# Attention phase of a four-layer kernel: from a loop over turns to one unrolled pipeline with an own order of steps on each engine

## Chip, cores and metric

The kernel runs on one core of one Trainium2 chip. The metric is the device time in microseconds (us) of one execution; several executions are timed and their median is told. Durations of single instructions come from one profiled execution.

## What is computed

Four layers follow each other on an activation of 8 sequences x 512 tokens x 128 features: a Mamba layer (phase "a"), a feed-forward layer with FP4-rounded operands (phase "b"), a causal attention with 16 heads of 8 features (phase "c"), and two layers of local attention with feed-forward parts (phase "d"). Each gets the layer norm of the sum so far. The change touches phase c alone:

```python
qkv = hidden_states @ w_attn.T + b_attn
q, k, v = jnp.split(qkv, 3, axis=-1)
q, k, v = (split(q), split(k), split(v))            # 16 heads of 8 features
w = jnp.einsum('bhnd,bhmd->bhnm', q, k) * jax.lax.rsqrt(float(D))
w = jnp.where(mask > 0, w, NEG)                     # causal
w = jax.nn.softmax(w, axis=-1)
attn = jnp.einsum('bhnm,bhmd->bhnd', w, v)
return attn @ w_proj.T + b_proj                     # and x = x + this
```

## The kernel before

The engines run their own programs and meet at semaphores. `attention_phase` works sequence by sequence. For one sequence of 512 tokens (4 tiles of 128):

- VectorE takes the statistics (`stats`, lines 95 and 99) and normalises (`normalise`, line 1094); TensorE transposes (`turn_x`, line 1360) and projects q and k (`project`, line 1365); ScalarE copies them out of PSUM with the bias (`take_qk`, line 1173).
- GpSimd splits q and k into three bfloat16 parts (`split_high` and `split_low`, lines 1309 to 1318). SyncE's queue stacks the parts by DMA into the operands `QS` and `KS` of the scores, so that one bfloat16 product gives the float32 one (`stack`, lines 1246 to 1258). A sequence needs 38 such DMAs, 19 for heads 0 to 7 (low half) and 19 for heads 8 to 15 (high half). QS and KS are there twice, for even and odd sequences.
- `scores` (lines 1393 and 1395) makes each head's scores with queries on the partitions: four products of 512, 384, 128 and 256 columns, and after each a 128-column product that adds the causal mask. They serve the maximum alone: VectorE reduces them (`maxima`, line 1103), the maxima of four heads are transposed (`turn_max`, line 1408), negated and split (`split_max`, lines 1110 and 1112), and written into rows of QS by two DMAs (`max_row`, line 1266).
- `shifted` (line 1421) makes the scores again, keys on the partitions, less the maximum; ScalarE takes the exponential (`exponentials`, line 1192), GpSimd clears what is above the diagonal (`keep_past`, lines 1298 and 1300), and `values` (line 1435) multiplies by the values and a column of ones, four heads at a time.
- `take_out`, `turn_back` and `divide` bring the result back to tokens on the partitions and divide by the sum; `turn_o` and `turned_out` transpose it; `out` (lines 1463 and 1464) projects, one product of 128 columns and one of a single row for the bias at each tile; `project_v` (lines 1370 and 1371) is built the same way. `add` (line 1134) adds to x, `next_stats` and `next_ln` (lines 1324 and 1328) normalise for phase d.

What sets the order: each engine has a function `turn` that goes through the 16 heads of a sequence in steps. In step s it makes the scores of head s, and other work at fixed steps: the shifted scores of head s - 9 (`LAG`), the values 14 and 15 steps behind, the next sequence's transposes at step 2 to 4 and its stacking at steps 7 to 13 (`STACK`), and the end of the sequence before. The turns of sequences 1 to 6 are a loop of three passes with two turns each; sequence 0, sequence 7 and a turn that only finishes are written out. PSUM has 8 banks, each with a fixed use: 0 to 2 for scores, 3 to 5 for shifted scores, 6 for values, 7 for the rest. The three banks of one head's scores are used again by the next head's.

```python
for s in range(H1):
    if now:
        scores(i, n, s, after)
    ...
    if head := behind(i, n, s, LAG, now, before):
        shifted(*head)
```

Phase a is written in another manner already: `pipeline` (line 128) walks a table of steps for each engine (`A_TENSOR_ORDER` and so on), where every step has a lag in sequences, for all sequences and without a loop. Phases a, b and d are the same in both kernels.

## Time and profile before

| | us |
|---|---|
| median of 3 runs | 1775.49 |
| lowest and highest | 1774.13, 1777.73 |
| the profiled execution | 1771.86 |
| its span in the trace | 1769.7 |
| work before and behind the span | 2.2 |

Phase c lies between 526 and 1027 us of the span. A page of the profile gives the busy time of each engine (PE is TensorE's matmuls, PEld its weight loads, DVE is VectorE, ACT is ScalarE, POOL is GpSimd, SPq SyncE's queue), the chain of waits and groups of instructions by line. One float32 product appears as two matmul records. A busy TensorE is not one at its peak.

### The profile page before, as it was taken

How to read it: one execution, taken by the hardware profiler on the slowest of the kernel's cores; microseconds unless marked ns; L12 is line 12 of the kernel's file. 1: busy time of each engine (PE TensorE's matmuls, PEld its weight loads, DVE VectorE, ACT ScalarE, POOL GpSimd, SP SyncE). 2: the span in 40 equal slices, each digit the busy share in tenths (PEclk: the TensorE clock that was granted, in tenths of full speed). 3: DMA queues.
4: the chain of work that ended last, by engine and by line, in shares of the span. 5: the costliest groups of instructions: out<-in, count | busy, mean ns of one | idle time of the engine just before them, and what ended most of it. 6: DMA issues, size and time to landing. Idle time of an engine off the chain costs nothing. (4 is left out here: it accounts for less than half of the span.)

```text
span 1769.7 us, 40724 instructions
## 1 busy us (share of the span) xinstructions
PE 1382.8 (78%) x15493; PEld 936.7 (53%) x15545; DVE 1208.5 (68%) x3052; ACT 886.6 (50%) x1607; POOL 1034.8 (58%) x1046
## 2 busy tenths in 40 slices
PE   2787887255541588888889848999999999999997
PEld 1566566133331245555455426666666666666664
DVE  2988886788874566666667345777777777777753
ACT  3665663223320155455455525566666666666652
POOL 4888784244444233444443367777777777777760
PEclk9898999577775699899999969999999999999999
DMA  3000000000000011111010010000000000000000
GB/s 102 1 1 1 1 1 1 0 0 0 0 1 22 27 34 32 40 38 32 26 32 28 2 79 5 5 5 5 6 5 5 5 5 5 11 11 11 11 11 22
DMA packets 34792, 27.85 MB, mean 16 GB/s; under 512 B 15026, under 2 KB 32627, under 8 KB 34611
## 3 DMA queue, kind: packets, MB, share of 16 engines
q1 hardware_dynamic: 34610, 25.34, 4.6%
q8 instruction: 126, 2.06, 0.5%
q14 instruction: 56, 0.45, 0.1%
HBM read 8.02 MB, written 2.10 MB: 6 GB/s over the span
## 5 line engine op out<-in xcount | busy, mean ns | idle before, releaser
L1103 DVE TENSOR_REDUCE c_mx<-banks 128x1 f32<-128x512 f32 (+3 forms) x512 | 214.1, 482 | 148.4 <-PE banks L1395 148.2
L1192 ACT ACTIVATE c_pt<-banks 128x512 f32<-128x512 f32 (+1 forms) x384 | 173.0, 529 | 148.8 <-PE banks L1421 114.4
L1797 POOL TENSOR_TENSOR d_ss<-d_ss,mhalf 128x16 f32<-128x16 f32 x64 | 187.7, 2932 | 5.3
L1298 POOL TENSOR_SCALAR_AFFINE_SELECT c_pt<-c_pt 128x384 f32<-128x384 f32 x128 | 67.0, 523 | 193.1 <-ACT c_pt L1192 192.5
L1802 POOL TENSOR_TENSOR d_qa<-d_qa,d_qb 128x1024 f32<-128x1024 f32 x64 | 150.6, 2363 | 0.0
L1393 PE MATMUL banks<-c_ks,c_qs 128*128 128x128 bf16 (+3 forms) x488 | 120.8, 319 | 25.7 <-DVE c_mx L1103 10.0
L1989 PE MATMUL banks<-d_wq,d_ht 128*128 128x512 f32 x256 | 126.8, 620 | 16.3 <-DVE d_qb L1678 10.0
L1395 PE MATMUL banks<-masks_sb 128*128 128x128 bf16 x512 | 99.3, 232 | 38.4 <-DMA c_ks<-in_ones 29.2
L431 POOL TENSOR_TENSOR a_yh<-a_yh,a_tp 128x511 f32<-128x511 f32 (+2 forms) x96 | 116.6, 1220 | 19.1 <-ACT a_tp L483 13.9
L1808 POOL TENSOR_TENSOR d_qn<-d_qa,d_ss 128x1024 f32<-128x1024 f32 x64 | 121.8, 1904 | 2.3
L1393 PEld LDWEIGHTS banks<-c_ks,c_qs 128*128 128x128 bf16 x512 | 52.6, 103 | 125.9 <-DVE c_mx L1103 38.4
L1874 ACT ACTIVATE d_sq<-banks 128x1024 f32<-128x1024 f32 x64 | 65.6, 1025 | 101.4 <-PE banks L1989 101.4
L1689 DVE TENSOR_REDUCE d_ss<-d_sq 128x16 f32<-128x1024 f32 x64 | 77.6, 1214 | 45.5 <-ACT d_sq L1874 45.5
L1421 PE MATMUL banks<-c_qs,c_ks 128*128 128x256 bf16 (+3 forms) x484 | 89.8, 302 | 7.3 <-DMA c_qs<-c_mhl 4.5
L2121 PE MATMUL banks<-d_va,d_pt 64*64 64x65 f32 x2048 | 86.2, 222 | 10.4 <-PE banks L2126 5.6
L1435 PE MATMUL banks<-c_pt,c_va 128*32 128x512 f32 (+3 forms) x1024 | 82.1, 439 | 8.6 <-POOL c_pt L1300 8.0
L2121 PEld LDWEIGHTS banks<-d_va,d_pt 64*64 64x64 f32 x2048 | 72.1, 134 | 31.1 <-PE banks L2126 14.5
L1700 DVE TENSOR_REDUCE d_mx<-banks 128x8 f32<-128x1024 f32 x64 | 75.3, 1219 | 13.9 <-PE banks L2063 13.6
L2126 PE MATMUL banks<-d_va,d_pt 64*64 64x65 f32 x1024 | 84.7, 223 | 0.0
L1918 ACT ACTIVATE d_pt<-banks 128x1024 f32<-128x1024 f32 (+2 forms) x80 | 64.6, 849 | 28.0 <-PE banks L2100 27.9
L1989 PEld LDWEIGHTS banks<-d_wq,d_ht 128*128 128x128 f32 x256 | 46.0, 195 | 60.8 <-issue 50.5
L953 PE MATMUL banks<-consts_sb,b_xw 128*128 128x128 f32 x32 | 8.9, 434 | 88.0 <-POOL b_xw L867 79.7
(287 smaller groups left out, 4096.0 us busy)
## 6 DMA issues: line engine op xcount, KB each, us to landing
c_qs<-c_part SPq DMA_DIRECT2D x96, 64.0 KB
c_ks<-c_part SPq DMA_DIRECT2D x192, 32.0 KB
out<-x SPq DMA_DIRECT2D x8, 256.0 KB, 2.6
d_hs<-y SPq DMA_DIRECT2D x64, 31.8 KB
d_w<-in_d_w SPq DMA_DIRECT2D x2, 857.0 KB, 8.1
d_wq<-in_d_wq SPq DMA_DIRECT2D x2, 832.0 KB, 6.1
c_qs<-c_mhl SPq DMA_DIRECT2D x64, 4.0 KB
d_hs<-y SPq DMA_DIRECT2D x48, 0.2 KB
```

The costliest lines, as they stand in the source:

```text
L431: done = p.tensor_tensor(YH[:, b, d:L], YH[:, b, d:L], TP[:, b, d - 1, 0:L - d], ALU.add)
L1103: last = v.tensor_reduce(MX[:, h // QUAD, h % 2, h % QUAD // 2, t:t + 1], banks[:, b, at:at + (t + 1) * P], AX.X, ALU.max)
L1192: a.activation(PT[h % (2 * QUAD)][:, at:at + n], banks[:, 3 + b, 0:n], ACT.Exp)\
L1393: pe.matmul(banks[:, b, at:at + (t + 1) * P], QS[n][:, h // 2, t * P:(t + 1) * P], KS[n][:, h, 0:(t + 1) * P], start=True, stop=False)
L1395: last = pe.matmul(banks[:, b, at + t * P:at + (t + 1) * P], identb, over_q, start=False, stop=True)
L1421: last = pe.matmul(banks[:, 3 + b, at:at + c], KS[n][:, h, t * P:(t + 1) * P], QS[n][:, h // 2, t * P:L], start=True, stop=True)
L1797: p.tensor_tensor(SS[:, 2, t, :], SS[:, 1, t, :], g["mhalf"][:, 0:2 * H2], ALU.pow)\
L1802: p.tensor_tensor(QA[:, t % 2, :], QA[:, t % 2, :], QB[:, t % 2, :], ALU.add)\
L1808: p.tensor_tensor(heads(QN[:, t, :], 2 * H2), heads(QA[:, t % 2, :], 2 * H2), bc(SS[:, 2, t, :], HD2), ALU.mult).then_inc(qk_ready[t].sem, 1)
L1989: last = pe.matmul(banks[:, at + c, :], HT[:, t * P:(t + 1) * P], wqkv(i, c))
L2121: return pe.matmul(place(h, qs), PT[low, t, h, qs], VA[low, t, h, :], start=start, stop=True, skip_group_check=not start)
L2126: return pe.matmul(place(h, qs), PT[high, t, h, low], VA[high, t, h, :], start=start, stop=True, skip_group_check=not start)
```

## The change

- The loop of turns goes. Each engine gets a table (`C_TENSOR_ORDER` with 80 steps, `C_VECTOR_ORDER`, `C_SCALAR_ORDER`, `C_POOL_ORDER`, `C_SYNC_ORDER`), and `pipeline` writes out 10 turns for 8 sequences. A step of lag 0 is of the newest sequence, lag 1 and 2 of the two before it. `C_BANK` gives each step its PSUM bank, so that a bank serves scores, shifted scores and other work by turns. `Count` gives the semaphore value that a step stands for.
- Heads go in pairs: `scores` has 3 steps for each pair, `maxima` reduces both heads with one instruction for each tile (32 instead of 64 reductions for a sequence), `shifted` has 5 steps for each pair with 512 columns each, `exponentials` takes 512 elements each (40 instead of 48).
- The bias of the values is no longer added in `project_v` (4 products less); it goes through the output projection once, in the set-up, and is added with that projection's bias to x (`BV`, `CB`, `offset` on GpSimd), so that `out` loses its 4 bias products too.
- `normalise` moves from VectorE (4 instructions) to GpSimd (2 instructions).
- The set-up stands ahead of all work: all clears and the 8 DMAs of `ones_rows`, and only then the first step.
- Between the parts of a stacking SyncE waits for the landing of the part before.

Cut to what matters (most of the diff is tables and the waits for single steps):

```diff
-LAG, TURN_MAX, VALUE, TAKE, TURN_BACK = 9, 5, 14, 16, 17
...
-STATS, NORMALISE, TURN, PROJECT, VALUES = 0, 2, 3, 4, 12
...
+C_TENSOR_ORDER = [(2, "shifted", 27), (1, "scores", 6), (2, "turn_back", 0), (2, "shifted", 26),
...
+C_SYNC_ORDER = [(1, "stack", 5), (1, "max_row", 0), (0, "stack", 0), (1, "max_row", 1), (0, "stack", 1),
+                (0, "stack", 2), (1, "max_row", 2), (0, "stack", 3), (1, "max_row", 3), (0, "stack", 4)]
+C_BANK = {("shifted", 27): 5, ("scores", 6): 0, ("turn_back", 0): 6, ("shifted", 26): 2, ("shifted", 25): 7,
...
+class Count:
...
+    def __init__(self, sem, order, name, count):
+        lags = [lag for lag, *step in order]
+        done = [(n - lag, *k) for n in range(count + max(lags)) for lag, step, *k in order
+                if step == name and 0 <= n - lag < count]
+        self.sem, self.value = sem, {step: n + 1 for n, step in enumerate(done)}
+
+    def at(self, i, *k):
+
...
+    stacked = [Step(sem("c_stacked%d" % j), n) for j, n in enumerate((160, 96, 48) * 2)]
...
             v.tensor_scalar(VEC[:, 0:1], VEC[:, 0:1], HD1 ** -0.5, None, ALU.mult).then_inc(set_v, 1)
+            v.tensor_scalar(BV[:], ones, VEC[:, 2:3], None, ALU.mult).then_inc(set_v, 1)
             v.memset(VA[0][:], 1.0).then_inc(set_v, 1)
             v.memset(QS[0][:], 0.0).then_inc(set_v, 1)
             v.memset(KS[0][:], 0.0).then_inc(set_v, 1)
+            v.wait_ge(set_c, 1)
+            v.tensor_copy(CB[:], banks[:, 7, 0:D]).then_inc(set_v, 1)
...
+            def maxima(i, k):
+                pair, piece = divmod(k, 3)
+                at, q = C_BANK["scores", k], pair // 2
...
+                if piece == 0:
+                    last = v.tensor_reduce(to(3), banks[:, at:at + 2, :], AX.X, ALU.max)
+                elif piece == 1:
+                    v.tensor_reduce(to(2), banks[:, at:at + 2, 0:3 * P], AX.X, ALU.max)
+                    last = v.tensor_reduce(to(0), banks[:, at:at + 2, 3 * P:4 * P], AX.X, ALU.max)
+                else:
+                    last = v.tensor_reduce(to(1), banks[:, at, :].rearrange("p (j c) -> p j c", j=2), AX.X, ALU.max)
+                last.then_inc(max_ready.sem, 1)
...
+            def exponentials(i, k):
+                pair, piece = divmod(k, 5)
+                at, slot = C_BANK["shifted", k], (2 * pair + piece % 2) % (2 * QUAD)
...
+                if piece < 4:
+                    block_at = 512 * (piece // 2)
+                    last = a.activation(PT[:, slot, block_at:block_at + 512], banks[:, at, :], ACT.Exp)
+                else:
+                    last = a.activation(PT[:, slot:slot + 2, K_AT[2]:K_AT[2] + 2 * P],
+                                        banks[:, at, :].rearrange("p (j c) -> p j c", j=2), ACT.Exp)
+                last.then_inc(p_ready.sem, 1)
...
-            def stack(i, n, high, wanted):
-
-                stacked = stacked_high if high else stacked_low
+            def stack(i, k):
+
+                high, wanted = divmod(k, 3)
                 slots = slice(HALF // 2, HALF) if high else slice(0, HALF // 2)
+                n = i % 2
+                if k == 0:
+                    sp.wait_ge(high_ready.sem, high_ready.at(i))
+                elif k == 1:
+                    sp.wait_ge(stacked[0].sem, stacked[0].at(i))
+                    sp.wait_ge(low_ready.sem, low_ready.at(i))
+                elif k == 2:
+                    sp.wait_ge(stacked[1].sem, stacked[1].at(i))
+                elif k == 3:
+                    sp.wait_ge(stacked[2].sem, stacked[2].at(i))
+                elif k == 4:
+                    sp.wait_ge(stacked[3].sem, stacked[3].at(i))
+                elif k == 5:
+                    sp.wait_ge(stacked[4].sem, stacked[4].at(i))
                 if wanted == 0:
-                    sp.wait_ge(t_ps.sem, t_ps.prior(i, 3 * (H1 if high else HALF) - 1, back=2))
                     sp.dma_start(QS[n][KM:KM + 4, slots, :].rearrange("p h t -> p (h t)"), ZERO[:])\
-                        .then_inc(stacked.sem, 16)
-                if not high:
-                    sp.wait_ge(part.sem, part.at(i, 2 * wanted))
+                        .then_inc(stacked[k].sem, 16)
                 for j, (qp, kp) in enumerate(PAIRS):
...
-                                     PART[64 * high:64 * high + 64, qp, 0, :]).then_inc(stacked.sem, 16)
...
                         for odd in range(2):
...
                             sp.dma_start(KS[n][to:to + HD1, heads, :], PART[at:at + 32, kp, 1, :])\
...
-            def max_row(i, q, n):
-
+                                .then_inc(stacked[k].sem, 16)
+
+            def max_row(i, q):
+                sp.wait_ge(m_split.sem, m_split.at(i, q))
                 for c in range(2):
-                    sp.wait_ge(m_split.sem, m_split.at(i, 2 * q + c))
                     at = KM + 2 * c
-                    sp.dma_start(QS[n][at:at + 2, 2 * q:2 * q + 2, :], MHL[:, q, c, :]).then_inc(m_row[q].sem, 16)
-
-            def turn(i, n, now=True, before=True, after=True):
-                for s in range(H1):
...
-            sp.wait_ge(set_v, 4)
-            sp.wait_ge(set_p, 1)
+                    sp.dma_start(QS[i % 2][at:at + 2, 2 * q:2 * q + 2, :], MHL[:, q, c, :]).then_inc(m_row[q].sem, 16)
+
+            sp.wait_ge(set_v, 6)
+            sp.wait_ge(set_p, 4)
             ones_rows(0)
-            for step in STACK.values():
-                stack(0, 0, *step)
-            sp.wait_ge(set_p, 4)
             ones_rows(1)
-            turns(sp, turn)
             sp.wait_ge(set_d, 128)
+            pipeline(C_SYNC_ORDER, dict(stack=stack, max_row=max_row), B)
...
+            def normalise(i):
+                p.wait_ge(rr_ready.sem, rr_ready.at(i))
+                p.tensor_tensor(V[:], sequence(X, i), bc(AG[:, :, 0], D), ALU.subtract).then_inc(centred.sem, 1)
+                p.wait_ge(centred.sem, centred.at(i))
+                p.wait_ge(rr_ready.sem, rr_ready.at(i))
+                p.tensor_tensor(V[:], V[:], bc(RR[:, 1, :], D), ALU.mult).then_inc(v_ready.sem, 1)
+
+            def offset(i):
+                p.wait_ge(v_ready.sem, v_ready.at(i))
+                xs = sequence(X, i)
+                p.tensor_tensor(xs, xs, CB[:].unsqueeze(1).to_broadcast([P, TL, D]), ALU.add).then_inc(x_ready.sem, 1)
+
+            def split_high(i):
+                p.wait_ge(qk_ready.sem, qk_ready.at(i, 0))
+                p.tensor_copy(PART[:, 0, :, :], QK[:]).then_inc(high_copy.sem, 1)
+                p.wait_ge(high_copy.sem, high_copy.at(i))
+                p.tensor_tensor(REST[:], QK[:], PART[:, 0, :, :], ALU.subtract).then_inc(high_ready.sem, 1)
...
-            start(pe, vt_ps, qk_ps, va_ps, s_ps, mt_ps, t_ps, o_ps, back_ps, ot_ps, y_ps)
+            pe.wait_ge(set_v, 2)
+            pe.matmul(banks[:, 7, 0:D], BV[:], WP[:], start=True, stop=False)
+            pe.matmul(banks[:, 7, 0:D], ones[0:1, :], ROW[0:1, D:2 * D], start=False, stop=True).then_inc(set_c, 1)
+            pe.wait_ge(set_v, 6)
+            pe.wait_ge(set_p, 4)
+            pe.wait_ge(set_d, 128)
...
             def project_v(i):
+                if i >= 1:
+                    pe.wait_ge(max_ready.sem, max_ready.at(i - 1, 20))
                 for t in range(TL):
                     ts = slice(t * P, (t + 1) * P)
-                    pe.matmul(banks[:, 0, ts], VT[:, ts], WQKV[:, 2 * P:3 * P], start=True, stop=False)
-                    last = pe.matmul(banks[:, 0, ts], ones[0:1, :], ROW[0:1, 0:D], start=False, stop=True)
+                    last = pe.matmul(banks[:, C_BANK["project_v",], ts], VT[:, ts], WQKV[:, 2 * P:3 * P])
                 last.then_inc(va_ps.sem, 1)
...
+                elif k == 3:
+                    pe.wait_ge(stacked[2].sem, stacked[2].at(i))
+                    if i >= 1:
+                        pe.wait_ge(max_ready.sem, max_ready.at(i - 1, 18))
...
+                elif k == 14:
+                    pe.wait_ge(stacked[5].sem, stacked[5].at(i))
+                    pe.wait_ge(max_ready.sem, max_ready.at(i, 0))
...
-                    pe.matmul(banks[:, 7, ts], OT[:, ts], WP[:], start=True, stop=False)
-                    last = pe.matmul(banks[:, 7, ts], ones[0:1, :], ROW[0:1, D:2 * D], start=False, stop=True)
+                    last = pe.matmul(banks[:, C_BANK["out",], ts], OT[:, ts], WP[:])
                 last.then_inc(y_ps.sem, 1)
```

How the steps stand now. SyncE's queue, the low half of one sequence: of before first. `c_ks0` and `c_qs0` are KS and QS of even sequences; the semaphores in brackets have the names under which they were first declared, since phases share them: `a_conv1` is `part` here.

```order
L1246 DMA c_qs0<-c_zero 4x2048 [waits a_z_ps1]
L1252 DMA c_qs0<-c_part 16x4x512 [waits a_conv1]
L1258 DMA c_ks0<-c_part 8x4x512 x2
L1252 DMA c_qs0<-c_part 16x4x512
L1258 DMA c_ks0<-c_part 8x4x512 x2
L1252 DMA c_qs0<-c_part 16x4x512
L1258 DMA c_ks0<-c_part 8x4x512 x2
L1258 DMA c_ks0<-c_part 8x4x512 [waits a_conv1]
L1258 DMA c_ks0<-c_part 8x4x512
L1252 DMA c_qs0<-c_part 16x4x512 x2
L1258 DMA c_ks0<-c_part 8x4x512 x2
L1258 DMA c_ks0<-c_part 8x4x512 [waits a_conv1]
```

And of the change, where `a_tap0`, `a_tap1` and `a_tap2` are `stacked[0]` to `stacked[2]`:

```order
L1393 DMA c_qs0<-c_zero 4x2048 [waits a_raw1,a_bn]
L1397 DMA c_qs0<-c_part 16x4x512
L1403 DMA c_ks0<-c_part 8x4x512 x2
L1397 DMA c_qs0<-c_part 16x4x512
L1403 DMA c_ks0<-c_part 8x4x512 x2
L1397 DMA c_qs0<-c_part 16x4x512
L1403 DMA c_ks0<-c_part 8x4x512 x2
L1403 DMA c_ks0<-c_part 8x4x512 [waits a_raw3,a_tap0]
L1403 DMA c_ks0<-c_part 8x4x512
L1397 DMA c_qs0<-c_part 16x4x512 x2
L1403 DMA c_ks0<-c_part 8x4x512 x2
L1403 DMA c_ks0<-c_part 8x4x512 [waits a_tap1]
```

The DMAs are the same; the queue now stops for a landing ahead of each part.

TensorE, where a sequence's first scores stand. Before, they open its turn, behind the values of the sequence before, whose shifted scores (`c_qs1,c_ks1`) still follow:

```order
L1435 MATMUL banks<-c_pt3,c_va1 32x128
L1376 ISA
L1383 ISA
L1393 MATMUL banks<-c_ks0,c_qs0 128x512
L1395 MATMUL banks<-masks_sb 128x128
L1383 REGISTER_ALU
L1393 MATMUL banks<-c_ks0,c_qs0 128x384
L1395 MATMUL banks<-masks_sb 128x128
```

In the change four of the new sequence's score steps stand late in the turn in which it is projected, among the shifted scores of the sequence before it:

```order
L1640 MATMUL banks<-c_qs1,c_ks1 128x384
L1640 MATMUL banks<-c_qs1,c_ks1 128x128
L1542 MATMUL banks<-c_ks0,c_qs0 128x512
L1543 MATMUL banks<-masks_sb 128x128
L1542 MATMUL banks<-c_ks0,c_qs0 128x512
L1543 MATMUL banks<-masks_sb 128x128
L1640 MATMUL banks<-c_qs1,c_ks1 128x256 x2
L1542 MATMUL banks<-c_ks0,c_qs0 128x256
L1543 MATMUL banks<-masks_sb 128x128
```

The first of these (`scores` step 3) is the one that waits for `stacked[2]`, the landing of the whole low half.

## Rows read from the trace of the kernel before

**Rows 1.** The page: busy time of each engine over the whole span.
```profile
PE 1382.8 (78%) x15493; PEld 936.7 (53%) x15545; DVE 1208.5 (68%) x3052; ACT 886.6 (50%) x1607; POOL 1034.8 (58%) x1046
```
**Rows 2.** Stretches, phases a and c: length, busy PE PEld DVE ACT POOL, clock, DMA, GB/s.
```profile
60.00:160.00 100.00, 80.86 (x432) 59.23 (x431) 89.17 (x228) 62.80 (x137) 85.40 (x96) 0.95 0.00 1
685.50:738.00 52.50, 45.92 (x394) 26.96 (x392) 35.36 (x105) 27.36 (x58) 22.92 (x42) 0.97 0.11 34
```
**Rows 3.** `add`, once for each sequence: queue side of the six in the loop.
```profile
L1134 DVEq FUSED_REGOPS  x6: 71/71/71, 685.4 to 948.1; - x6
```
**Rows 4.** Who waited for whom, two turns (737 to 842 us).
```profile
DVE c_mx L1103 <- PE banks L1395: 30.2, 20, 4.0
```
**Rows 5.** TensorE in order of time: one head's scores, shifted scores, values, out.
```profile
782.86 0.38 PE L1393 MATMUL banks<-c_ks,c_qs 128*128 128x512 bf16 x1
...
783.63 0.61 PE L1456 MATMUL banks<-consts_sb,c_on 128*128 128x128 f32 x4
...
784.07 0.71 PE L1421 MATMUL banks<-c_qs,c_ks 128*128 128x512 bf16 x4
...
784.71 1.71 PE L1435 MATMUL banks<-c_pt,c_va 128*32 128x512 f32 x16
786.35 0.39 PE L1393 MATMUL banks<-c_ks,c_qs 128*128 128x512 bf16 x1
...
787.67 0.39 PE L1463 MATMUL banks<-c_wp_sb,c_ot 128*128 128x128 f32 x2
...
790.90 0.86 PE L1435 MATMUL banks<-c_pt,c_va 128*32 128x256 f32 x16
...
791.69 0.39 PE L1393 MATMUL banks<-c_ks,c_qs 128*128 128x512 bf16 x1
```
**Rows 6.** Groups by form, two turns: reductions and exponentials of 512 elements.
```profile
L1103 DVE TENSOR_REDUCE c_mx<-banks 128x1 f32<-128x512 f32 x32 | 22.0, 688 | 30.2 <-PE banks L1395 30.2
L1192 ACT ACTIVATE c_pt<-banks 128x512 f32<-128x512 f32 x64 | 34.7, 594 | 39.0 <-PE banks L1421 27.0 <-remote 12.0
```
**Rows 7.** Start of phase c in order of time, the clears and VectorE's `normalise`.
```profile
527.24 1.80 POOL L1344 MEMSET c_zero<- 4x2048 bf16 x1 [5.66 <-POOLq L2297]
...
532.82 3.47 DVE L1080 MEMSET c_ks<- 128x4096 uint32 x1 [0.80 <-issue]
...
539.13 12.69 DVE L1094 TENSOR_SCALAR c_v<-x,c_ag,c_rr 128x128 f32<-128x128 f32 x4 [1.59 <-POOL c_rr L106]
...
549.36 1.81 POOL L1348 MEMSET c_va<- 128x2048 f32 x1
```
**Rows 8.** From the first transposes to the first scores: projection, splits, stacking.
```profile
551.31 1.12 PE L1360 MATMUL banks<-consts_sb,c_v 128*128 128x128 f32 x4 [26.35 <-DVE c_v L1094]
...
553.17 3.78 PE L1365 MATMUL banks<-c_vt,c_w_sb 128*128 128x512 f32 x4 [0.74 <-ACT c_vt L1167]
...
556.99 0.69 ACT L1173 ACTIVATE c_qk<-banks,c_vec_sb 128x512 f32<-128x512 f32 x1 [0.96 <-PE banks L1365]
...
558.99 2.12 POOL L1311 TENSOR_TENSOR c_rest<-c_qk,c_part 128x1024 f32<-128x1024 f32 x1
...
571.42 0.61 SPq L1246 DMA_DIRECT2D c_qs<-c_zero  x1
...
584.89 2.70 SPq L1238 DMA_DIRECT2D c_ks<-in_ones  x4
...
589.07 0.10 PEld L1393 LDWEIGHTS banks<-c_ks,c_qs 128*128 128x128 bf16 x1 [28.98 <-DMA c_ks<-in_ones]
```
**Rows 9.** DMA issues by line: count, KB each, median us to landing.
```profile
out<-x SPq DMA_DIRECT2D x8, 256.0 KB, 2.6
```
**Rows 10.** The end of phase c in order of time.
```profile
1008.94 2.36 PE L1435 MATMUL banks<-c_pt,c_va 128*32 128x512 f32 x32 [1.53 <-POOL c_pt L1300]
...
1014.69 0.79 PE L1463 MATMUL banks<-c_wp_sb,c_ot 128*128 128x128 f32 x2 [0.69 <-ACT c_ot L1206]
...
1025.63 1.04 POOL L1328 TENSOR_TENSOR y<-y,c_y_rr 128x512 f32<-128x512 f32 x1 [0.20 <-POOL y L1324]
```

844 lines of the change are left out of this document (538 added, 306 removed).

## The prediction

> **What bounds the kernel now.** The page comes first: TensorE is the busiest engine, at 78% of the span [rows 1]. That is a mean over four phases, and the change is in one, so the next view is the busy time by stretch. Phase c goes at a steady pace: the six additions in the loop lie between 685.4 and 948.1 us, five turns in 262.7, so 52.5 us for a sequence [rows 3]. One such turn has 45.9 us of TensorE, 35.4 of VectorE, 27.4 of ScalarE and 22.9 of GpSimd [rows 2]. TensorE comes first, and no engine is full. The chain of waits shows why: VectorE waits 30.2 us in two turns for scores [rows 4], and TensorE in turn has only three banks for them. The engines take turns where they could work together.
>
> What does TensorE need by itself? From starts to starts [rows 5]: one head's scores 0.77 us (782.86 to 783.63), one head's shifted scores 0.64 (784.07 to 784.71), the values of four heads 1.64 (to 786.35) plus 0.79 (790.90 to 791.69), so 2.43, and `out`, eight products, 3.2 (787.67 to 790.90), thus 0.4 a product. Four transposes take 0.44 (783.63 to 784.07), one 0.11. The projection of q and k is 3.8 at the start [rows 8], where the clock was low; I take half, 1.9. A sequence: scores 16 x 0.77 = 12.3, shifted 16 x 0.64 = 10.2, values 4 x 2.43 = 9.7, projection 1.9, `project_v` and `out` 3.2 each, 28 transposes 3.1. Together 43.6, near the 45.9 in the row. So 8.9 us of each 52.5 are waits and low clock (0.97 in that turn).
>
> **The change on the engines.** The 8 bias products go: 3.2 us, which leaves TensorE 40.4. VectorE loses 4 instructions of `normalise` and 32 reductions that become part of longer ones; 0.69 us is one of 512 elements [rows 6]. It was at 35.4 and stays below TensorE whatever the fixed part is, so I cost it at nothing: TensorE's work covers it. ScalarE gets 40 exponentials of 0.59 [rows 6] where it had 32 of these and 16 shorter ones; it stays far below as well. If TensorE's cover went, VectorE's 35 would be next.
>
> GpSimd gets `normalise` and `offset`, three instructions of about 1.04 us, by the one of the same form [rows 10], so about 26 in a turn. `normalise` alone is 2.3 us there with its hand-over; on VectorE it took no more than its four short instructions. It ends before `turn_x`, which waits on TensorE's own position in its table, so I cost it at nothing; without that cover it is 1.2 us a turn. The Trainium skill, "GPSIMD Engine Reference", section 4.1, speaks against this move: it puts elementwise work on VectorE, GpSimd being about twice as slow with two inputs. What that would make of the time is a rival below.
>
> **What sets the new pace.** With the tables, a turn is a cycle through two engines' queues. One way is TensorE's own: from `scores` step 3 of a new sequence (front, second pair of excerpts) to the end of the next `project` it has 12 score steps of 24 (6.2 us), 18 shifted steps of 40 (4.6), two values (4.9), `out` (1.6), ten transposes (1.1) and `project` (1.9): 20.3 us. The other way is a chain that TensorE waits for, from `project` to `scores` step 3 of the same sequence:
> - `take_qk` 0.7 [rows 8] and 0.1 to get there: 0.8.
> - `split_high`, and only then the first DMA, because the new stacking waits for both of its instructions: from 557.68 (556.99 + 0.69) to 561.11, 3.4 us [rows 8].
> - 19 DMAs. The high half's stood from 571.42 to 584.89: 13.5 us [rows 8].
> - three landings, two between the parts and one at the end, where before there was none between them. No row has the landing of these DMAs. The last small ones were issued by 587.59 and released TensorE at 589.07: 1.5 us [rows 8]. The row of 256 KB has 2.6 [rows 9]. These transfers have 16 to 64 KB, between the two, so I take 2.0 and keep 1.5 and 2.6 for the range: 3 x 2.0 = 6.0.
>
> That chain is 23.7 us, and the turn 20.3 + 23.7 = **44.0 us**. In the 23.7 TensorE has 20.1 of its own work, so it waits 3.6 in each turn. The SyncE queue by itself needs 27 + 1.4 + 5 x 2.0 = 38.4, which fits. The Trainium skill, "DMA: Bandwidth & Descriptors", in its anatomy of one DMA, gives some 2.0 us of fixed cost for every transfer, most of it completion; by it alone the turn would be the same 44.0.
>
> **The start.** All clears come first. GpSimd's are 1.8 + 12.0 (539.1 to 551.2) from 527.2: to 541. VectorE's are 6.9 us (3.5 for KS and as much for the two others) beside them. But `normalise` took 12.7 us beside GpSimd's clears [rows 7], so they may go one after the other: to 548. Between the ends I take 544.7, as the row is of another operation. Then 8 DMAs (2 x 2.7) and a landing of 1.5: TensorE begins at 551.6, as before (551.3). To the end of `take_qk` 6.4, the splits 3.4, low half and landings 19.5: first scores at 580.9, not 589.1, since the second `ones_rows` no longer stands behind and the low half is enough. The high half lands at 600.4. `scores` step 14 waits for it, and in TensorE's table the projection of sequence 1 stands behind that step: 5.2 more at low clock, then the chain of 23.7: `scores` step 3 of sequence 1 at 629.3.
>
> **The sum.** Six more such steps at 44.0: 893.3. The rest of that turn is 8.1, and the turn without a new sequence 34.6 (40.4 less 5.8 for its part): 936. The last turn has 23 exponentials of 0.59 and three copies of 0.6, 15.5, and `keep_past`, 1.7, ahead of the last values; from there 17.7 as before (1008.94 to 1026.67), less four bias products of 0.72 at that low clock (2.9) [rows 10], 14.8: 32. The end is at 968, not 1026.7. Phase c loses 58.7 us; phase d, which follows, is the same. The profiled execution, 1771.9, would take 1713.2. It lies 3.6 under the median, so against that I forecast 1775.5 - 58.7 = **1716.8**.
>
> **Rivals.**
> - *TensorE is the bound all through.* If a landing is shorter or the stacking gets ahead of its place, a turn is TensorE's 40.4. For it: only 3.6 us are between. Against: nothing in the tables lets `project` slip ahead of its place. 6 x 3.6 less: 1695.
> - *The waits come back.* Before, 8.9 of 52.5 were waits and low clock, on 43.6 of work. If the same share (0.20) stays on the 20.3 that the chain does not cover, the turn is 48.1. For it: the tables are fixed, and each step waits for a bank. Against: phase a has such tables and its fullest engine was at 89% [rows 2]. 6 x 4.1 more: 1741.
> - *GpSimd is late with `normalise`*, and each of 7 turns starts 1.2 later: 1725. The skill's rule above is this one. Against it: 3 us of reserve before `turn_x` in the tables.
> - *Slower: the landings.* SyncE's queue is a cycle of 28.4 us and five landings. With L for one, the six turns grow by 6 x (28.4 + 5L - 44.0) and the start by six times (L - 2.0); that is 58.7 from L = 4.6 on. At 6 us it is 1716.8 + 86 + 24 = 1827. For it: nothing else in phase c waits for a landing so often. Against: both rows end at or under 2.6.
>
> **How the numbers follow.** Forecast 0.45, TensorE's bound 0.25, waits 0.22, GpSimd 0.03, landings 0.05. The range reaches from TensorE's bound with landings of 1.5 (six in the start, 3 less) and the early start (3.5 less), 1688, to the waits with landings of 2.6 (six in the start, 3.6 more) and the late start (3.5 more), 1748. About 0.2% (3.5 us) is what a measurement of this kernel can tell from no change. Only the last case is slower; between it and the others little lies near zero: faster 0.94, same 0.01, slower 0.05.
>
> **What would show it.** In the profile after: `add` every 44 us, not 52.5; TensorE's wait before the first scores of a sequence put down to the DMA into `c_ks` or `c_qs`, some 3.6 us in each turn; SyncE's queue with gaps of 1.5 to 2.6 us between the parts of a stacking; first scores near 581; no record of a bias product in the turns; the phase's end near 968. A pace of 40 without that wait is the first rival, many short waits of TensorE for `c_mx` and `c_pt` the second, a wait of `turn_x` for `c_v` the third. The forecast is wrong if the pace is over 50, or if phase d changes.

## The result

The changed kernel takes 1715.3 us (median of 4 runs, 1714.0 to 1716.4), the kernel before 1774.8 in the same comparison (4 runs). The ratio is 0.9666, with a 95% interval of 0.9645 to 0.9688. The forecast was 1716.8, the range 1688 to 1748.

### The profile page after: what moved, and what is told of

Its sections match the earlier page's. It is cut to its first block and busy times, and to the rows that moved or that the text cites. A ratio compares the mean times of both kernels' runs of the same rounds, so it can differ in the third digit from the quotient of the medians.

```text
span 1712.9 us, 38179 instructions
## 1 busy us (share of the span) xinstructions
PE 1338.3 (78%) x15421; PEld 923.1 (54%) x15421; DVE 1180.6 (69%) x2766; ACT 884.3 (52%) x1543; POOL 1057.1 (62%) x1070
## 5 line engine op out<-in xcount | busy, mean ns | idle before, releaser
L1347 ACT ACTIVATE c_pt<-banks 128x512 f32<-128x512 f32 x256 | 141.7, 603 | 66.8 <-PE banks L1640 66.5
L1542 PE MATMUL banks<-c_ks,c_qs 128*128 128x384 bf16 (+3 forms) x512 | 123.1, 315 | 61.6 <-DMA c_qs<-c_part 57.6
L431 POOL TENSOR_TENSOR a_yh<-a_yh,a_tp 128x511 f32<-128x511 f32 (+2 forms) x96 | 115.9, 1213 | 20.3 <-ACT a_tp L483 15.1
L1206 DVE TENSOR_REDUCE c_mx<-banks 128x2 f32<-128x1024 f32 x64 | 78.1, 1221 | 64.7 <-PE banks L1543 63.7
L1640 PE MATMUL banks<-c_qs,c_ks 128*128 128x128 bf16 (+3 forms) x512 | 100.4, 309 | 12.2 <-DMA c_qs<-c_mhl 9.0
L1990 DVE TENSOR_REDUCE d_mx<-banks 128x8 f32<-128x1024 f32 x64 | 75.3, 1219 | 13.5 <-PE banks L2353 13.2
L2085 POOL TENSOR_SCALAR d_ss<-d_ss 128x16 f32<-128x16 f32 x64 | 16.3, 255 | 100.7 <-DVE d_ss L1979 100.7
L1752 PE MATMUL banks<-c_pt,c_va 128*32 128x512 f32 (+3 forms) x1024 | 75.5, 436 | 2.8 <-POOL c_pt L1480 2.8
```

The source lines that it names most:

```text
L431: done = p.tensor_tensor(YH[:, b, d:L], YH[:, b, d:L], TP[:, b, d - 1, 0:L - d], ALU.add)
L1347: last = a.activation(PT[:, slot, block_at:block_at + 512], banks[:, at, :], ACT.Exp)
L1542: pe.matmul(to, q[:, t * P:(t + 1) * P], key[:, 2 * pair + j, 0:(t + 1) * P], start=True, stop=False)
L1640: return pe.matmul(to[:, at:at + (TL - t) * P], key[:, 2 * pair + j, t * P:(t + 1) * P], q[:, t * P:L], start=True, stop=True)
L1990: v.tensor_reduce(MX[:, t, :].rearrange("p (r c) -> p r c", r=2), banks[:, at:at + 2, :].rearrange("p r (c k) -> p r c k", c=4), AX.X, ALU ...
```

## The profile after

The page, busy time of each engine over the whole span of 1712.9 us, which answers to [rows 1]:

```profile
span 1712.9 us, 38179 instructions
PE 1338.3 (78%) x15421; PEld 923.1 (54%) x15421; DVE 1180.6 (69%) x2766; ACT 884.3 (52%) x1543; POOL 1057.1 (62%) x1070
```

The shares say nothing of where the time went: TensorE has 78% of the span as before. Two steady turns of phase c as stretches answer to the second line of [rows 2]. The columns are the stretch, its length, the busy time of TensorE, its weight loads, VectorE, ScalarE and GpSimd, the granted clock, the DMA share and GB/s. Each stretch goes from the first DMA of a stacking to the next:

```profile
653.61:698.01 44.40, 39.38 (x373) 25.00 (x376) 31.58 (x65) 26.45 (x50) 25.97 (x45) 0.96 0.12 38
698.01:741.79 43.78, 39.39 (x373) 25.00 (x376) 31.70 (x65) 26.45 (x50) 25.96 (x45) 0.96 0.12 39
```

These two are 44.4 and 43.8 us, where it was 52.5 [rows 3]. TensorE is busy for 39.4 of it (45.9 before), VectorE for 31.7 (35.4), GpSimd for 26.0 (22.9), as `normalise` and `offset` are now there.

TensorE in order of time, the instructions of one turn that wait or that the prediction speaks of; the bracket is the idle time ahead of the instruction and what ended it:

```profile
716.09 0.39 PE L1542 MATMUL banks<-c_ks,c_qs 128*128 128x512 bf16 x1 [2.94 <-DMA c_qs<-c_part]
...
717.54 1.92 PE L1788 MATMUL banks<-c_wp_sb,c_ot 128*128 128x128 f32 x8
...
734.79 0.28 PE L1542 MATMUL banks<-c_ks,c_qs 128*128 128x256 bf16 x1 [1.02 <-DMA c_qs<-c_part]
735.79 1.94 PE L1526 MATMUL banks<-c_vt,c_w_sb 128*128 128x512 f32 x4
...
753.62 1.06 PE L1533 MATMUL banks<-c_w_sb,c_vt 128*128 128x128 f32 x8
759.88 0.39 PE L1542 MATMUL banks<-c_ks,c_qs 128*128 128x512 bf16 x1 [2.91 <-DMA c_qs<-c_part]
```

The first row is `scores` step 3 of a new sequence, which waits 2.94 us for the low half of the stacking. The third is `scores` step 14, which waits 1.02 for the high half, and right behind it stands `project` of the next sequence. The last is step 3 again, 43.79 us after the first. `out` (line 1788) and `project_v` (line 1533) no longer have bias products.

SyncE's queue in the same turn shows why the halves land when they do:

```profile
698.01 0.64 SPq L1393 DMA_DIRECT2D c_qs<-c_zero  x1
...
709.19 4.44 SPq L1403 DMA_DIRECT2D c_ks<-c_part  x4
713.68 0.60 SPq L1397 DMA_DIRECT2D c_qs<-c_part  x1
714.32 1.29 SPq L1410 DMA_DIRECT2D c_qs<-c_mhl  x2
716.06 0.64 SPq L1393 DMA_DIRECT2D c_qs<-c_zero  x1
...
727.78 4.45 SPq L1403 DMA_DIRECT2D c_ks<-c_part  x4
732.26 0.60 SPq L1397 DMA_DIRECT2D c_qs<-c_part  x1
...
741.79 0.64 SPq L1393 DMA_DIRECT2D c_qs<-c_zero  x1
```

Two issues of this form take 1.38 us, so four take some 2.8; the 4.44 has a stop of 1.6 us in it, the wait for a landing between two parts. From the end of the last issue of the low half (714.28) to its landing, at which SyncE begins the high half (716.06), 1.8 us pass. The high half's last issue ends at 732.86, and TensorE goes on at 734.79.

The start of phase c and its end, in order of time, answer to [rows 7, 8] and [rows 10]:

```profile
529.58 1.79 POOL L1422 MEMSET c_zero<- 4x2048 bf16 x1 [5.04 <-POOLq L2587]
529.70 13.82 DVE L1141 TENSOR_SCALAR c_bv<-consts_sb,c_vec_sb 128x128 f32<-128x128 f32 x1
...
552.54 1.09 PE L1515 MATMUL banks<-consts_sb,c_v 128*128 128x128 f32 x4 [7.45 <-DMA c_ks<-in_ones]
...
580.43 0.61 PE L1542 MATMUL banks<-c_ks,c_qs 128*128 128x512 bf16 x1 [20.55 <-DMA c_qs<-c_part]
...
626.27 0.39 PE L1542 MATMUL banks<-c_ks,c_qs 128*128 128x512 bf16 x1 [1.81 <-DMA c_qs<-c_part]
...
894.62 0.51 PE L1542 MATMUL banks<-c_ks,c_qs 128*128 128x512 bf16 x1 [3.49 <-DMA c_qs<-c_part]
...
968.90 1.04 POOL L1495 TENSOR_TENSOR y<-y,c_rry 128x512 f32<-128x512 f32 x1
```

Phase c goes from 529.6 to 969.9, 440.4 us. Before it went from 527.2 [rows 7] to 1026.7 [rows 10], 499.4. It is 59.0 shorter. What follows it takes 743.0 in both executions (1712.9 - 969.9 and 1769.7 - 1026.7). Where phase c begins is not the same in every execution, 526.7 to 534.4 us in the kernels below, though all that lies ahead of it is the same code, and what follows it takes 742.3 to 747.0 in them. So a total below is read from the ratio to the kernel before, and what happened inside from the length of phase c in the profiled execution, taken as here, and from the **pace**: the time from the stacking's first DMA of the second sequence to that of the eighth, divided by six. In the kernel after that is (875.99 - 608.24) / 6 = 44.6 us; single turns take 43.8 to 45.4.

## The experiments

Each edit is made to the changed kernel. To compare, a kernel's total is set against the changed kernel by the difference of the two ratios times 1775 us. The two intervals together make such a difference uncertain by 5 to 10 us.

### Without the stops for a landing

```diff
 elif k == 2:
-    sp.wait_ge(stacked[1].sem, stacked[1].at(i))
 elif k == 3:
-    sp.wait_ge(stacked[2].sem, stacked[2].at(i))
...
-    pe.wait_ge(stacked[2].sem, stacked[2].at(i))
+    for part in range(3):
+        pe.wait_ge(stacked[part].sem, stacked[part].at(i))
```

All five of SyncE's waits for a landing go (parts 1 to 5); TensorE waits for the three parts of a half itself.

> Of the changed kernel (1715.3 us), SyncE no longer waits for a landing between the parts of a stacking; TensorE waits for all three parts of a half instead of the last. Theory (the pace of 43.8 us is the stacking's: issue plus landings): a turn loses the 4.5 us that SyncE waits, until TensorE's own work of about 40 is the bound, so add every 40 us, six turns 21 less, the start about 7 less: 1687 us. Rival (the hand-overs of banks hold the pace, and the DMA wait only stands where the slack is): the turn stays at 43 or more, only the start is shorter: 1707.

Measured: 1680.3 us (1674.0 to 1689.8), ratio 0.9453 (0.9427 to 0.9480), 38 us less than the changed kernel, pace 40.8. One of its turns as a stretch:

```profile
688.63:728.76 40.13, 37.28 (x367) 23.76 (x376) 31.49 (x65) 26.45 (x50) 25.93 (x45) 1.00 0.13 43
```

The stops for a landing were in the cycle: without them the turn falls to 40.1 here. In a turn of the changed kernel the stops that show add up to some 4.0 us (0.3, 1.6, 0.5 and 1.6), and the pace fell by 3.8.

TensorE alone is not the bound now, though 40 is near the 40.4 that the prediction's first rival gave it. It is busy for 37.3 of the 40.1, and it still waits for the high half. SyncE's queue and TensorE's next wait, in order of time:

```profile
742.85 0.27 PE L1625 MATMUL banks<-consts_sb,c_mx 128*16 128x128 f32 x1
743.92 1.28 SPq L1401 DMA_DIRECT2D c_qs<-c_mhl  x2
...
761.59 0.27 PE L1533 MATMUL banks<-c_ks,c_qs 128*128 128x256 bf16 x1 [0.45 <-DMA c_qs<-c_part]
```

The first row is `turn_max`. SyncE has issued the low half by 743.11 and stops 0.8 us for `max_row` (line 1401), which needs `split_max` and so `turn_max`; it comes 1.07 us behind `turn_max` in each turn from the third on. The high half follows, and `scores` step 14 waits for it. So the turn is a chain through both engines: TensorE to `turn_max`, `max_row`, the high half and its landing, step 14, `project`, the splits. Work of TensorE ahead of `turn_max` is on that chain.

In this turn the granted clock is 1.00, and the same instructions keep TensorE busy for 37.3 us, not 39.4. In the changed kernel `out` starts 1.5 us after the end of the wait of 2.94. It takes 1.92 us there, at a granted clock of 0.50 (the level of 1.2 GHz), and 1.05 here, at 1.00 (2.4 GHz):

```profile
717.54:719.46 1.92, 1.92 (x10) 1.80 (x9) 1.13 (x2) 1.09 (x2) 1.01 (x3) 0.50 0.18 58
```

So such a wait can cost its length and something more in the clock of what follows. In the first step, from the first stacking to the second, another 8.6 us go (45.9 before the edit, 37.3 after it), as every landing of the first sequence stands in the open. Phase c is 33.0 us shorter in the profile (407.4 for 440.4); the other 5 of the 38 lie outside it or within what such a difference can tell. The expectation had 28: the stops cost about what it said, but its bound, TensorE's own work, was not what was left.

### Without two of the stops

```diff
-elif k == 4:
-    sp.wait_ge(stacked[3].sem, stacked[3].at(i))
-elif k == 5:
-    sp.wait_ge(stacked[4].sem, stacked[4].at(i))
```

TensorE waits for all parts of the high half, as above.

> The changed kernel without SyncE's two landing waits inside the high half (ahead of its second and third part); those of the low half, and the one between the halves, stay. In the profile after, the four issues of c_ks from 727.78 take 4.45 us where four of 0.69 are 2.8, so 1.7 us there are the wait for a landing, and the other one shows 0.4. Theory (SyncE's queue is in the closing cycle, so that its waits count one for one): 1.7 to 2.1 a turn, seven turns, 12 to 15 less, 1701. Rival (only TensorE's wait for the high half, 1.0 us, is to be had): 7 less, 1708. Rival (the low half then comes late): no change, 1715.

Measured: 1704.0 us (1701.8 to 1704.9), ratio 0.9578 (0.9539 to 0.9616), 16 less, phase c 12.5 shorter, pace 43.0, which is 1.6 less a turn. In SyncE's queue the stop is gone:

```profile
717.16 2.87 SPq L1399 DMA_DIRECT2D c_ks<-c_part  x4
```

One stop of 1.6 (4.45 - 2.87) goes, and the turn gets 1.6 shorter in the mean of six, between 0.1 and 3.9 in single ones: in the mean SyncE's queue counts one for one, and the high half is in the cycle as the low half is.

### The bias products back in project_v

```diff
-last = pe.matmul(banks[...], VT[:, ts], WQKV[:, 2 * P:3 * P])
+pe.matmul(banks[...], VT[:, ts], WQKV[:, 2 * P:3 * P], start=True, stop=False)
+last = pe.matmul(banks[...], ones[0:1, :], ROW[0:1, 0:D], start=False, stop=True)
```

> The changed kernel with the four bias products back in project_v (1.6 us of TensorE a sequence), and the value bias out of the set-up's constant. Theory: they stand between project and the first scores of the next sequence, where TensorE waits 2.9 us in each turn for the stacking, so they cost nothing: 1715 to 1718 us, and that wait falls to about 1.3. Rival (every us of TensorE counts): 8 x 1.6 more, 1728.

Measured: 1733.1 us (1731.3 to 1735.6), ratio 0.9763 (0.9741 to 0.9785), 17 us more, phase c 17.5 longer, pace 47.2. My theory, that TensorE's wait takes them up, fell, and even the rival's price was too low. TensorE in one turn, behind `project_v`, which starts at 715.66:

```profile
721.94 0.39 PE L1542 MATMUL banks<-c_ks,c_qs 128*128 128x512 bf16 x1 [0.59 <-DMA c_qs<-c_part]
...
741.16 0.40 PE L1542 MATMUL banks<-c_ks,c_qs 128*128 128x256 bf16 x1 [3.19 <-DMA c_qs<-c_part]
...
743.05 2.69 PE L1525 MATMUL banks<-c_vt,c_w_sb 128*128 128x512 f32 x4
```

The wait before `scores` step 3 fell from 2.9 to 0.6: the 2.3 us that the products take were indeed taken up there. But the wait before step 14 grew from 1.0 to 3.2, and `project` behind it takes 2.7 us, in the turns next to it up to 3.7, instead of 1.9. SyncE's queue in that turn shows one cause:

```profile
719.53 0.60 SPq L1397 DMA_DIRECT2D c_qs<-c_part  x1
721.39 1.29 SPq L1410 DMA_DIRECT2D c_qs<-c_mhl  x2
722.73 0.64 SPq L1393 DMA_DIRECT2D c_qs<-c_zero  x1
```

`max_row` (line 1410) is issued between the halves and waits for `split_max`, and that for TensorE's `turn_max`, which now comes later, at 720.31. In the changed kernel `turn_max` comes at 712.11 and `max_row` follows the low half without a gap (714.28, 714.32), so that it falls within the landing wait ahead of the high half and costs nothing. It could have started at 713.2, 1.07 us behind `turn_max`, so the reserve is 1.1 us, and 0.4 more of the landing wait behind `max_row`: 1.5 in all, less than the 2.3 that were added. From the low half's first DMA to the high half's, the last five of the six turns take 19.7 us on average here (19.84, 18.85, 20.08, 19.50, 20.19), against 18.5 (18.70, 18.05, 18.06, 19.48, 18.41): 1.2 of the 2.2 us by which these turns grew. In the turn before them it is 23.2 against 18.0. The rest, 1.0, lies between the high half and the next stacking, and goes with the clock behind the longer second wait. The stretches around `project`, first the changed kernel, then this one:

```profile
735.00:741.80 6.80, 6.80 (x55) 4.25 (x57) 5.29 (x11) 4.31 (x8) 4.65 (x6) 1.00 0.01 1
```
```profile
741.00:749.80 8.80, 8.59 (x54) 5.22 (x58) 5.34 (x11) 4.29 (x8) 3.17 (x2) 0.81 0.00 1
```

Moving `max_row` behind the high half's first part, which would take the first cause away, was not tried. By the code, no other wait keeps the high half from being written over the queries of two sequences before while TensorE still reads them, so such an edit would need one.

### The bias products back in out

The same edit in `out`, and the constant without the product that held it.

> The changed kernel with the four bias products back in out (1.6 us of TensorE a sequence). Theory: they stand in the other stretch, from the first scores to the next project, where TensorE's only wait is 1.0 us for the landing of the high half: 0.6 a turn over six turns, 1.6 in the turn behind and 2.9 at low clock in the tail: 1723 us, and the wait for the high half is gone. Rival (they are hidden as in project_v but for the tail): 1718. Rival (every us counts): 1731.

Measured: 1742.8 us (1740.6 to 1745.3), ratio 0.9813 (0.9793 to 0.9833), 26 us more, phase c 30.9 longer, pace 47.8. That is more than even the last rival had (1731). One turn:

```profile
764.50 0.39 PE L1541 MATMUL banks<-c_ks,c_qs 128*128 128x512 bf16 x1 [2.91 <-DMA c_qs<-c_part]
...
766.56 0.64 PE L1787 MATMUL banks<-c_wp_sb,c_ot 128*128 128x128 f32 x2
767.13 0.79 PE L1788 MATMUL banks<-c_row_sb,consts_sb 1*128 1x128 f32 x2
```

`out` stands behind the wait for the low half, not ahead of it, and where the clock is low after that wait: it takes 5.6 us here (766.56 to 772.19), 3.5 in the three turns where the granted clock over it is 0.9, and 1.0 to 1.9 in the changed kernel. The wait before step 3 is the same 2.9, since these products lie on the other side of it; the only cover is the wait of 1.0 before step 14, and it did not go, as expected, but shrank to 0.4 to 1.2 in five turns of six. The six turns make 19 us; the rest is behind the last stacking's first DMA, where three `out` stand: from there to the end of phase c it takes 107.7 us for 94.0.

### What a one-row product costs

Three kernels without the stops, where work of TensorE ahead of `turn_max` is on the chain that sets the pace: the bias products in `project_v`; the same with all 128 rows in the second product; and four one-row products grouped behind the four full ones. The second adds another constant than the bias, and the third overwrites the projected values, so these two serve the timing alone.

```diff
 e8: +last = pe.matmul(banks[...], ident, CB[:], start=False, stop=True)
 e9: +for t in range(TL):
 e9: +    last = pe.matmul(banks[...], ones[0:1, :], ROW[0:1, 0:D], start=True, stop=True)
```

> The kernel of e1_no_landing (no landing waits between the parts of a stacking: 1680.3 us, a turn of 40.2, TensorE at the full granted clock) with the four bias products of project_v back, as in e2_bias_v. There is no long wait here in which they can hide. In the profile of e2 project_v takes 3.2 us at the full clock (810.02 to 813.24) and without them 0.9. Theory (a bias product is worth 0.6 us, not the 0.4 of the prediction, as the product beside it is slower too): 2.3 a turn, eight turns, 18.5, 1699. Rival (the price of the prediction, 0.4): 12.8, 1693 if all eight count with both records, 1687 if each product is 0.4 once (1.6 a turn would be 12.8 less what waits take up).

> As e7_bias_v_free, but the second product of each pair has all 128 rows (identity times the constant c_cb) in place of one row of ones: same count, same output columns, same accumulation. It adds another constant than the bias. Theory (what is dear is the one-row product between full ones): eight records at the 0.11 us of the plain ones, 0.9 us a turn, 7 in all, 1687.5. Rival (what is dear is that the second product accumulates on what the first has just written): as e7, 1699.

> As e7_bias_v_free, but the four products of the projection first and then the four one-row products, none accumulating (the value projection is overwritten by the bias, so this kernel leaves the projected values out). Theory (dear is the change between full and one-row products, of which there are seven in e7 and one or two here): about 1.2 us a turn, 1690. Rival (a one-row product is slow wherever it stands, 0.4 each): 1.7 a turn, 1694. Rival (the accumulation): 0.9, 1687.5.

Measured, with the kernel without the stops as the base; the length of the group is from the first product's start to that of the instruction behind it, at the full clock:

| second products | time (us) | ratio | phase c | pace | group (us) |
|---|---|---|---|---|---|
| none | 1680.3 | 0.9453 (0.9427 to 0.9480) | 407.4 | 40.8 | 0.90 |
| 4 full, alternating | 1683.5 | 0.9473 (0.9457 to 0.9489) | 408.9 | 41.5 | 1.78 |
| 4 one-row, grouped | 1690.3 | 0.9516 (0.9500 to 0.9532) | 410.2 | 42.0 | 2.07 |
| 4 one-row, alternating | 1700.2 | 0.9556 (0.9527 to 0.9584) | 424.4 | 43.7 | 3.23 |

The two alternating kernels, weight loads (PEld) and products (PE) in order of time, first with one-row products, then with full ones:

```profile
742.83 0.29 PEld L1524 LDWEIGHTS banks<-c_row_sb,consts_sb 1*128 1x128 f32 x2
742.83 0.48 PE L1524 MATMUL banks<-c_row_sb,consts_sb 1*128 1x128 f32 x2
743.25 0.30 PEld L1523 LDWEIGHTS banks<-c_w_sb,c_vt 128*128 128x128 f32 x2
743.25 0.49 PE L1523 MATMUL banks<-c_w_sb,c_vt 128*128 128x128 f32 x2
```
```profile
735.54 0.30 PEld L1524 LDWEIGHTS banks<-c_cb,consts_sb 128*128 128x128 f32 x2
735.65 0.39 PE L1524 MATMUL banks<-c_cb,consts_sb 128*128 128x128 f32 x2
735.76 0.30 PEld L1523 LDWEIGHTS banks<-c_w_sb,c_vt 128*128 128x128 f32 x2
735.87 0.39 PE L1523 MATMUL banks<-c_w_sb,c_vt 128*128 128x128 f32 x2
```

Full behind full, a product follows the one before it after 0.22 us, and its weights load 0.11 us ahead of it, while the other still runs. Where a one-row product and a full one take turns, each follows after 0.42, and its load does not start ahead. The loads themselves take as long in both, 0.29 and 0.30 for two. In this the trace agrees with the Trainium skill, "TensorE: Matmul & The Clock Gate", section on LDWEIGHTS, by which the time of a weight load goes with the columns and not with the rows. What the runs add is that the change between the two forms is dear: 0.2 us each time, 1.4 of the 2.3 us that four such products cost. Accumulation is not the cause, since the full products accumulate too. The theory holds.

The pace of the last row grew by 2.9, 0.6 more than the group. The chain named above shows how. From the low half's first DMA to `turn_max` the shortest of six turns has 14.1 us without second products, 14.9 with full ones, 15.2 grouped and 16.4 alternating, all at the full granted clock: it grows by what the group does. But in three turns of six the alternating kernel has a clock of 0.91 to 0.92 from the low half to the high one, and `turn_max` comes after 17.3 to 17.9. SyncE's stop for `max_row` grows along (0.8, 1.7, 2.0, and 3.1 to 4.4), and from the high half's first DMA to the next low half it stays 23.3 to 23.7 in most turns of all four.

### Full-row products with the stops

The same four full products in the changed kernel, stops kept.

> The changed kernel, landing waits kept, with four full-row products (identity times c_cb) added to project_v, 0.9 us of TensorE a turn as e8_bias_full shows (where e2_bias_v added 2.3 with one-row products and cost 2.6 a turn). It adds a constant to the values that does not belong there. Theory (SyncE's stacking is the cycle, and TensorE's wait of 2.9 us for the low half takes up work ahead of it, as long as turn_max is not late for SyncE's next max_row and the clock is not lower): the wait before scores 3 falls from 2.9 to 2.0, the turn stays 44.5, 1715 to 1718. Rival (each us of TensorE counts): 0.9 x 8, 1722.5. A turn that grows by more than 0.9 would speak for the clock.

Measured: 1722.5 us (1713.5 to 1724.7), ratio 0.9673 (0.9624 to 0.9722), which can't be told from the 0.9666 of the changed kernel; pace 44.9. The median lies on the rival's figure, but the kernel before took 1778.1 in that comparison, and the interval of the ratio, 9 us to either side, holds both; it is phase c, 440.9 us for 440.4, that speaks for the theory. TensorE's waits:

```profile
721.24 0.39 PE L1542 MATMUL banks<-c_ks,c_qs 128*128 128x512 bf16 x1 [2.05 <-DMA c_qs<-c_part]
...
739.84 0.28 PE L1542 MATMUL banks<-c_ks,c_qs 128*128 128x256 bf16 x1 [0.92 <-DMA c_qs<-c_part]
```

The wait before step 3 fell by the 0.9 us of the products, the other one stayed. So cover is real, but it ended before its 2.9 us were used up: 0.9 fits within the reserve of 1.5 that `max_row` has, 2.3 does not.

### normalise back on VectorE

```diff
-(0, "deviation"), (0, "normalise"), (2, "keep_past", 5),
+(0, "deviation"), (2, "keep_past", 5),
...
-(1, "maxima", 4), (1, "maxima", 7),
+(1, "maxima", 4), (0, "normalise"), (1, "maxima", 7),
```

> The changed kernel with normalise back on VectorE, four instructions, in its table behind maxima 4. Theory: the operation has reserve on either engine and the pace is the stacking's, so nothing moves but the start: 1713 to 1718 us. Rival (GpSimd's two slow instructions delay turn_x and with it the stacking): 1.2 us a turn less, 1708.

Measured: 1718.4 us (1716.8 to 1720.5), ratio 0.9681 (0.9660 to 0.9702), phase c 441.8, pace 44.6. The move to GpSimd is worth nothing that can be told. The Trainium skill, "GPSIMD Engine Reference", section 4.1, prefers VectorE for elementwise work with two inputs, as about twice as fast. The trace agrees in direction: VectorE's four instructions take 0.34 us each in this run, 1.4 together, GpSimd's two 1.04 each in the changed kernel. But nobody waits for them there:

```profile
730.62 1.04 POOL L1439 TENSOR_TENSOR c_v<-c_v,c_rr 128x512 f32<-128x512 f32 x1
```
```profile
732.73 0.61 PE L1515 MATMUL banks<-consts_sb,c_v 128*128 128x128 f32 x4
```

In the changed kernel `normalise` ends at 731.7, 1.1 us ahead of the transposes of `turn_x`, which follow the instruction before them without idle time. The reserve is 1.1 and not the 3 of the prediction.

### The maxima of one head each

```diff
-last = v.tensor_reduce(to(3), banks[:, at:at + 2, :], AX.X, ALU.max)
+for j in range(2):
+    last = v.tensor_reduce(one(j, 3), banks[:, at + j, :], AX.X, ALU.max)
```

> The changed kernel with the maxima of one head each again (64 reductions a sequence in place of 32), all else as it is. The reductions over two heads save VectorE 32 fixed parts. Theory (VectorE is covered by the stacking cycle, so that its share of the change is worth nothing): VectorE's busy time goes from 31.6 to some 36 us a turn of 44, the time by less than 3 us, 1715 to 1718. Rival (TensorE waits for the score banks that VectorE frees): its waits for c_mx grow in each turn by up to the 0.3 us of a piece times the pieces that bind, 1 to 2 us a turn, 1723 to 1731.

Measured: 1720.1 us (1710.6 to 1722.4), ratio 0.9663 (0.9635 to 0.9691), pace 44.6. One of its turns:

```profile
703.23:747.34 44.11, 39.42 (x371) 25.02 (x368) 33.39 (x97) 26.46 (x50) 26.01 (x45) 0.96 0.12 39
```

VectorE's busy time grows by 1.8 us for 32 instructions more, 0.06 each, to 33.4 and not to some 36, and the turn stays; phase c takes 441.4. VectorE's share of the change is worth nothing, as the prediction had it. The size that I expected of the fixed part was wrong.

### The clears and the start wait

```diff
-p.memset(VA[1][:], 1.0).then_inc(set_p, 1)
-p.memset(QS[1][:], 0.0).then_inc(set_p, 1)
-p.memset(KS[1][:], 0.0).then_inc(set_p, 1)
...
+v.memset(VA[1][:], 1.0).then_inc(set_v, 1)
+v.memset(QS[1][:], 0.0).then_inc(set_v, 1)
+v.memset(KS[1][:], 0.0).then_inc(set_v, 1)
```

> The changed kernel with GpSimd's three clears of the set-up (c_va, c_qs, c_ks, second buffers) moved to VectorE, behind its own. In the profile after, VectorE's scaling of c_bv takes 13.82 us (529.70 to 543.52) while GpSimd clears (529.58 to 543.43), and VectorE's own three clears end at 543.52 as well, so the set-up ends then. VectorE clears c_ks in 3.47 us where GpSimd takes 6.91. Theory (VectorE stands still beside GpSimd's clears): the scaling takes 0.2 us, the six clears 7, the set-up ends near 536.8, 6.7 us earlier, and the whole chain behind it moves up with it: 1708.5. Rival (the 13.8 us are the scaling's own, or the wait is for something else): the set-up ends 3.5 later, 1719.

Measured: 1715.4 us (1713.8 to 1719.8), ratio 0.9652 (0.9612 to 0.9693), no difference that can be told. From the start of phase c to the first DMA of the first stacking it is 34.6 us (526.74 to 561.29), where the changed kernel has 32.7 (529.58 to 562.30): 1.8 longer, not 6.7 shorter. VectorE in order of time:

```profile
526.86 1.77 DVE L1141 TENSOR_SCALAR c_bv<-consts_sb,c_vec_sb 128x128 f32<-128x128 f32 x1
527.51 1.76 DVE L1142 MEMSET c_va<- 128x2048 f32 x1
529.65 1.76 DVE L1143 MEMSET c_qs<- 128x2048 uint32 x1 [0.38 <-issue]
532.21 3.47 DVE L1144 MEMSET c_ks<- 128x4096 uint32 x1 [0.80 <-issue]
536.06 1.76 DVE L1145 MEMSET c_va<- 128x2048 f32 x1 [0.38 <-issue]
```

The scaling of `c_bv` now ends after 1.8 us, so the 13.8 in the changed kernel were a wait beside GpSimd's clears. But VectorE's own three clears take from 527.5 to 536.1 with gaps of 0.4 to 0.8 between them, so six take 17, and that replaces the 13.8 of GpSimd. Part of the difference comes back, as the product that makes the constant no longer stands behind the clears. My sum of 7 us for six clears had left the gaps out, and had taken 3.5 us for the three where the records alone make 7.0.

> e1_no_landing (1680.3) with the clears on VectorE as in e6_clears_vector and without TensorE's start wait for the rows of ones (SyncE itself still waits for them). The clears: 6.7 us. The start wait: in the profile after, turn_x has its c_v at 550.4 and waits till 552.5, so 2.1. Theory: 1680.3 - 6.7 - 2.1 = 1671.5. Rival (with the clears gone, something else, the issue of the eight DMAs of ones on SyncE, 5.5 us, sets when the stacking begins): 1675.

```diff
 pe.wait_ge(set_p, 1)
-pe.wait_ge(set_d, 128)
```

With this wait gone, the clears on VectorE and the stops out: 1682.8 us (1681.8 to 1684.3), ratio 0.9463 (0.9425 to 0.9500), the same as with the stops out alone. From the start of phase c to the first stacking it is 32.5 us (531.60 to 564.10), so the start wait gave back its 2.1 and the clears took 1.8. The expectation, 1671.5, took over the 6.7 us of the run before it, which that run did not show. The version to keep is the one without the stops, 0.9453 of the kernel before.

## Why the prediction was right, and where it was not

**The sum.** Phase c is 59.0 us shorter, by the forecast 58.7. `scores` step 3 of the second sequence was forecast at 629.3 and comes at 626.3, that of the eighth at 893.3 and comes at 894.6, and the end at 968 and comes at 969.9, in an execution in which phase c began 2.3 us later.

**The bound.** It is the stacking's chain, as predicted. The stops taken out gave 38 us (33.0 in phase c), two of them 16 (12.5). TensorE took up 0.9 us of extra work in a turn and VectorE 1.8 without a longer one, and GpSimd's turn without `normalise` gained nothing.

**The turn, 44.0 predicted, 44.6 measured.** Two terms were off, in opposite directions. The means are of the six turns from one `scores` step 3 to the next, which take 44.7:
- TensorE's stretch from `scores` step 3 to the end of `project` was put at 20.3. It is 22.1 (21.6 to 23.3; 716.09 to 737.73 in the turn shown). The step that failed was to treat the high half as free in a steady turn: step 14 waits 1.0 to 2.8 us for it, and I had placed that wait in the start only. The granted clock over this stretch is 0.92 to 0.93, for which the prediction had no term.
- The chain was put at 23.7. It is 22.6 (22.1 to 23.6). In the turn shown, 22.1 (737.73 to 759.88): to the end of `take_qk` 0.8 and the splits 3.3, as predicted, then 18.1 to step 3 for 19.5. The 19 issues are 13.1, not 13.5. Of the three landings of 2.0 the first hardly shows (0.3, as `max_row`'s 1.3 is issued inside it, which I had left out), the second is 1.6 and the last 1.8. The Trainium skill, "DMA: Bandwidth & Descriptors", in its anatomy of one DMA, gives some 2.0 us of fixed cost to a transfer that GpSimd issues. The landings here, of transfers that SyncE issues, are a little under it, 1.6 to 1.8.

The queue's own need was put at 27 + 1.4 us of issue. It is 26.2 + 5.2, as the four `max_row` of a sequence take 1.3 each; so the sum 28.4 + 5L of the last rival began 3 us too low.

That the sum came within a microsecond is in part luck of two errors.

**The start.** TensorE began 23.0 us after phase c did, predicted 24.4; the clears ended after 13.9, predicted 17.5, so they ran beside each other and not one after the other. From there to the first scores it took 27.9 (predicted 29.3), and from these to `scores` step 3 of the second sequence 45.8 (48.4): landings shorter than 2.0. So the start was 5.4 us shorter than the forecast made it, six turns of 44.7 were 4.4 longer (268.3 against 264.0), and what follows them 0.6 longer (75.3 against 74.7). Errors of both signs, and phase c came out 0.4 from its forecast.

**TensorE's own work.** The bias products were priced at 0.4 us each, 3.2 a turn. The runs show 0.58 each at the full clock, 4.6 a turn, since a one-row product also holds up the full ones beside it; the average over a mixed group can't be used as the price of one member. So TensorE needs less by itself than the 40.4 of the prediction: it is busy for 37.3 at the full clock. That error did not touch the forecast, because TensorE was not the bound there. For the rival "TensorE is the bound" the 40.4 is near the 40.8 of the kernel without the stops by chance, as the turn there closes through `max_row` and the high half.

**Costed at nothing.** `normalise` on GpSimd and the reductions of VectorE: right, both shown by undoing them. Taking out the bias products was costed as 3.2 of TensorE's time under the cover of the chain. Undone one place at a time they cost 17 and 26 us, 43 of the 59, though not tried together. What the new order of steps and the unrolling are worth by themselves is not shown: no run puts the loop back, and none takes the bias products out of the kernel before. The cover of 2.9 us held 0.9 us of extra work and not 2.3. Two things in the trace say why: SyncE's queue holds `max_row`, which waits for TensorE, between its DMAs, and the clock is lower behind the longer wait before step 14. How the 1.0 us a turn beyond the queue divides among the clock and other waits stays open.

**The rivals.** Short waits for `c_mx` and `c_pt` did not come back: from 550 to 930 us no group of them adds up to more than 2.4 us before products, or 3.7 before weight loads. `normalise` was not late. The landings stayed under 2.
